# A fused transformer block: ScalarE instead of VectorE writes the row maxima into the queries and scales the gathered expert rows, GpSimd adds them

## The diff under test

ScalarE copies the transposed maxima from PSUM into `QT`, once for each strip's 16 rows, in place of VectorE's addition over all 128 rows; for that the maxima move from rows 48 to 63 of a strip to rows 32 to 47, and the last 16 rows of parts (the second high part of the queries, the low part of the keys) move to rows 48 to 63. The copy gets a signal of its own (`m_in`). The weighing of a gathered tile becomes four scalings on ScalarE, and GpSimd adds the four rows in three additions before the gate.

```diff
 KC = DIM // P
 PAIRS = HEADS // 2
 STRIP = 64
-MROW = 48
+MROW = 32
 OG = 4
 SCALE = HD ** -0.5
 NEG = -1e9
...
         xc_loaded = signals("xc_loaded", 16)
         out_stored = signals("out_stored", 16)
         gateb_loaded = signals("gateb_loaded", 16)
-        summed = signal("summed", TOP_K)
+        summed = signal("summed", 1)
+        added = signal("added", 3)
+        m_in = signal("m_in", PAIRS)
         gated = signal("gated", 1)
...
+            def s_free(b, f):
+
+                if f < 0:
+                    wait(pe, m_in, b, 0)
+                elif f % S_FILLS == S_FILLS - 1:
+                    pe.wait_ge(m_in.sem, m_in.at(b, f // S_FILLS + 1))
+                else:
+                    pe.wait_ge(s_used.sem, s_used.at(b, f // S_FILLS * (S_FILLS - 1) + f % S_FILLS + 1))
+
             def fill_s(b, p, k):
                 f = p * S_FILLS + k
-                wait(pe, s_used, b, f - 1)
+                s_free(b, f - 2)
                 bank = ps_s[:, f % 2, :]
                 if k == S_FILLS - 1:
                     pe.wait_ge(m_ready.sem, m_ready.at(b, p + 1))
...
                 f = h * T_FILLS + k
                 if k == 0 and h % 2 == 0:
-                    pe.wait_ge(s_used.sem, s_used.at(b, (h // 2 + 1) * S_FILLS))
+                    pe.wait_ge(m_in.sem, m_in.at(b, h // 2 + 1))
                 wait(pe, exp_done, b, f - 1)
                 bank = ps_t[:, f % 2, :]
                 p = h // 2
...
                 nc.scalar.activation(probs[:, h % PROB_BUFS, at:at + n], ps_t[:, f % 2, 0:n], ACT.Exp, scale=SCALE)\
                     .then_inc(exp_done.sem, 1)
+            def maxima_in(b, p):
+
+                f = p * S_FILLS + S_FILLS - 1
+                ac.wait_ge(s_filled.sem, s_filled.at(b, f + 1))
+                for i in range(2):
+                    rows = slice(STRIP * i + MROW, STRIP * i + MROW + HD)
+                    ins = copy(QT[rows, p, :], ps_s[rows, f % 2, :])
+                ins.then_inc(m_in.sem, 1)
+
+            def weigh(c, t):
+
+                n = combine_no(c, t)
+                ac.wait_ge(gathered[n % 2].sem, gathered[n % 2].at(n // 2 + 1, 0))
+                w = w_tok[:, PART_OF[c] % 3, tile_in_part(c, t), :]
+                for j in range(TOP_K):
+                    ins = nc.scalar.activation(yg[:, n % 2, j, :], yg[:, n % 2, j, :], ACT.Copy, scale=w[:, j:j + 1])
+                ins.then_inc(summed.sem, 1)
+
             def x_out(q):
                 ac.wait_ge(xt_done.sem, q + 1)
...
                     if slot is not None:
                         slot_b(slot)
                     exps(b, 2 * p + 1, 1)
+                    if p + 1 < PAIRS:
+                        maxima_in(b, p + 1)
                     exps(b, 2 * p + 1, 2)
+                    if b in COMBINE and p >= 4:
+                        weigh(COMBINE[b], p - 4)
                     if p and p % 2 == 0:
                         o_out(b, p // 2 - 1)
                     if p == PROLOGUE_PAIR and b and PART_OF[b] != PART_OF[b - 1]:
...
                 src = work[:, 0, :].rearrange("p (s h d) -> p s h d", s=2, d=HD)
-                for i, (dst, step) in enumerate(((QS, 2), (KS, 1))):
-                    view = dst[:, :, 0:MROW].rearrange("p h (s d) -> p s h d", d=HD)[:, 0:step + 1:step]
+                for i, (dst, step) in enumerate(((QS, 3), (KS, 1))):
+                    view = dst[:, :, :].rearrange("p h (s d) -> p s h d", d=HD)[:, 0:step + 1:step]
                     nc.scalar.activation(view.bitcast(F32R), src[:, i:i + 1].broadcast_to([P, 2, HEADS, HD]), ACT.Copy)\
                         .then_inc(rounded.sem, 1)
...
                     tail_unit(u)
+                if more:
+                    maxima_in(n, 0)
                 k = PART_OF[b]
...
+            maxima_in(0, 0)
             for b in range(BATCH):
                 attention(b)
                 tail(b)
             part_begin(len(PARTS) - 1)
-            for q in range(FIRST_DUO[-1], ALL_DUOS):
-                slot_a(q)
-                slot_b(q)
+
+            def left(s):
+                if 1 <= s <= LEFT_TILES:
+                    weigh(*left_tile(s - 1))
+
+            for i in range(DUOS[-1]):
+                slot_a(FIRST_DUO[-1] + i)
+                slot_b(FIRST_DUO[-1] + i)
+                if i in LEFT_AT:
+                    left(LEFT_AT[i])
             part_end(len(PARTS) - 1)
+            for s in range(EARLY_TILES, LEFT_TILES + 2):
+                left(s)
         @block.vector
...
-            def maxima_in(b, p):
-                f = p * S_FILLS + S_FILLS - 1
-                ve.wait_ge(s_filled.sem, s_filled.at(b, f + 1))
-                tt(QT[:, p, :], ps_s[:, f % 2, :], QT[:, p, :].bitcast(F32), ALU.add).then_inc(s_used.sem, 1)
-
-
...
                 buf = gt[:, q % 2, :, :]
                 u = ps_m[q % 2][:].rearrange("p (j s n) -> p j s n", j=2, s=2)[:, :, 1, :]
                 tt(buf, buf, u, ALU.mult).then_inc(a_done.sem, 1)
-
-            def weigh(c, t):
-
-                n = combine_no(c, t)
-                ve.wait_ge(gathered[n % 2].sem, gathered[n % 2].at(n // 2 + 1, 0))
-                w = w_tok[:, PART_OF[c] % 3, tile_in_part(c, t), :]
-                y = yg[:, n % 2, :, :]
-                ts(y[:, 0, :], y[:, 0, :], w[:, 0:1], None, ALU.mult).then_inc(summed.sem, 1)
-                for j in range(1, TOP_K):
-                    ve.wait_ge(summed.sem, summed.at(n, j))
-                    stt(out=y[:, j, :], in0=y[:, j, :], scalar=w[:, j:j + 1], in1=y[:, j - 1, :], op0=ALU.mult, op1=ALU.add)\
-                        .then_inc(summed.sem, 1)
             def norm1(b, first):
                 if first:
...
                     reds(5)
                     if p + 1 < PAIRS:
                         maxima(b, p + 1)
-                        maxima_in(b, p + 1)
-                    if b in COMBINE and p >= 4:
-                        weigh(COMBINE[b], p - 4)
                     if b < LAST:
                         if p == 2:
...
             def add_stream(c, t):
                 n = combine_no(c, t)
-                y = yg[:, n % 2, TOP_K - 1, :]
+                y = yg[:, n % 2, 0, :]
                 po.wait_ge(summed.sem, summed.at(n + 1, 0))
+                for i, (a, c_) in enumerate(((0, 1), (2, 3), (0, 2))):
+                    if i == 2:
+                        po.wait_ge(added.sem, added.at(n, 2))
+                    po.tensor_tensor(yg[:, n % 2, a, :], yg[:, n % 2, a, :], yg[:, n % 2, c_, :], ALU.add).then_inc(added.sem, 1)
+                po.wait_ge(added.sem, added.at(n, 3))
                 if t == 0:
                     po.wait_ge(gateb_loaded[c % 2].sem, gateb_loaded[c % 2].at(c // 2 + 1, 0))
...
                 wait_apart(po, o_tr, b - 1, TILES, po_passed)
-                po.memset(QS[:, :, MROW:STRIP], 0.0).then_inc(consts_set.sem, 1)
+                po.memset(QS[:, :, MROW:MROW + HD], 0.0).then_inc(consts_set.sem, 1)
                 po.memset(KS[:, :, MROW:MROW + 2], 1.0).then_inc(consts_set.sem, 1)
-                po.memset(KS[:, :, MROW + 2:STRIP], 0.0).then_inc(consts_set.sem, 1)
+                po.memset(KS[:, :, MROW + 2:MROW + HD], 0.0).then_inc(consts_set.sem, 1)
```

More of the change, by code:

```diff
@@ L286, in build @@
         rexp_done = signal("rexp_done", 1)
-        s_used = signal("s_used", PAIRS * S_FILLS)
+        s_used = signal("s_used", PAIRS * (S_FILLS - 1))
         m_high = signal("m_high", PAIRS)
@@ L699, in attention @@
                 if b < LAST:
-                    pe.wait_ge(s_used.sem, s_used.at(b, PAIRS * S_FILLS))
+                    pe.wait_ge(m_in.sem, m_in.at(b, PAIRS))
                     h1_transposes(b + 1)
@@ L1146, in maxima @@
             def maxima(b, p):
-                ve.wait_ge(s_used.sem, s_used.at(b, p * S_FILLS + 6))
+                ve.wait_ge(s_used.sem, s_used.at(b, (p + 1) * (S_FILLS - 1)))
                 wait(ve, s_filled, b, p * S_FILLS)
@@ L1291, in low_qk @@
                 tt(QS[:, :, HD:2 * HD].bitcast(F32R), src[:, 0], QS[:, :, 0:HD], ALU.subtract)
-                tt(KS[:, :, 2 * HD:3 * HD].bitcast(F32R), src[:, 1], KS[:, :, 0:HD], ALU.subtract)\
+                tt(KS[:, :, 3 * HD:4 * HD].bitcast(F32R), src[:, 1], KS[:, :, 0:HD], ALU.subtract)\
                     .then_inc(low_ready.sem, 1)
@@ L1548, in tail @@
                     maxima(n, 0)
-                    maxima_in(n, 0)
                 place_tokens(b)
@@ L1596, in _ @@
             maxima(0, 0)
-            maxima_in(0, 0)
             for b in range(BATCH):
@@ L1602, in _ @@
             table_out(len(PARTS) - 1)
-            def left(s):
-                if 1 <= s <= LEFT_TILES:
-                    weigh(*left_tile(s - 1))
             for i in range(DUOS[-1]):
@@ L1610, in _ @@
                 up(FIRST_DUO[-1] + i)
[L1611 to L1614, removed]
         @block.gpsimd
```

## The program it belongs to

```python
h = _layernorm(x, axis=-1) * (1 + ca) + sa
x = x + ga * attn(h)                       # rope, 16 heads, causal softmax
h = _layernorm(x, axis=-1) * (1 + cb) + sb
combine = route(h)                         # weights w of the top 4 experts of a token
out = 0
for e in range(E):
    y_e = silu(h @ w_gate[e].T) * (h @ w_up[e].T) @ w_down[e].T
    out = out + combine[:, e:e + 1] * y_e
x = x + gb * out
```

## The kernel as it stood

| | us |
|---|---|
| median of 3 executions | 2646.93 |
| lowest, highest | 2644.99, 2650.29 |
| the profiled execution, its own time | 2640.37 |
| its span in the profile | 2638.3 |

### Profiler output for the unedited kernel

The page is one execution under the profiler, slowest core; times in us unless marked ns, Lnnn a source line. Parts: engine busy times, 40 slices in busy tenths (PEclk is TensorE's granted clock), DMA queues, the critical chain, the costliest instruction groups (busy, mean ns, idle before and its releaser), DMA issues. The chain is left out here.

```text
span 2638.3 us, 37491 instructions
## 1 busy us (share of the span) xinstructions
PE 1982.0 (75%) x10384; PEld 1427.8 (54%) x10384; DVE 1455.6 (55%) x4818; ACT 1071.1 (41%) x2162; POOL 937.9 (36%) x1307
## 2 busy tenths in 40 slices
PE   4777787768888888878888887978788787657710
PEld 3555545545656565746556564746556574546610
DVE  3655656574656565574656566575656566513322
ACT  3343434434545453535445353535445353223300
POOL 2113233232221313152433526153442516144467
PEclk9778787878888897979888788969888788889965
DMA  5010101021313131142323232142323222255543
GB/s 179 1 40 33 40 25 48 24 73 48 99 39 99 39 94 51 53 142 73 110 68 106 72 101 84 55 134 73 118 68 98 81 88 88 94 161 181 174 124 115
DMA packets 172248, 224.00 MB, mean 85 GB/s; under 512 B 21872, under 2 KB 151424, under 8 KB 170512
## 3 DMA queue, kind: packets, MB, share of 16 engines
q1 hardware_dynamic: 147472, 154.46, 18.6%
q0 software_dynamic: 24576, 67.14, 7.9%
HBM read 129.16 MB, written 100.75 MB: 87 GB/s over the span
## 5 line engine op out<-in xcount | busy, mean ns | idle before, releaser
L910 ACT ACTIVATE probs<-ps_t 128x512 f32<-128x512 f32 (+1 forms) x768 | 394.4, 527 | 732.7 <-PE ps_t L542 728.2
L1141 DVE CUSTOM_DVE_ANT_0 ps_s<-ps_s,mask 128x512 f32<-128x512 f32 (+3 forms) x1024 | 488.6, 512 | 203.7 <-PE ps_s L529 197.1
L529 PE MATMUL ps_s<-KT,QT 128*128 128x256 f32 (+2 forms) x1024 | 406.0, 445 | 150.5 <-DVE mmax L1141 139.9
L542 PE MATMUL ps_t<-QT,KT 128*128 128x256 f32 (+2 forms) x1024 | 399.9, 440 | 53.9 <-DVE QT L1163 36.6
L1647 POOL DMA_INDIRECT sorted_x<-h_tok,place_u x256 | 255.0, 996 | 465.7 <-DVE place_u L1422 394.3
L529 PEld LDWEIGHTS ps_s<-KT,QT 128*128 128x128 f32 x1024 | 241.4, 247 | 266.6 <-DVE mmax L1141 236.2
L592 PE MATMUL ps_m<-w_exp,hT 128*128 x1280 | 337.2, 410 | 54.5 <-ACT hT L900 46.3
L542 PEld LDWEIGHTS ps_t<-QT,KT 128*128 128x128 f32 x1024 | 236.8, 245 | 130.5 <-DVE QT L1163 90.1
L592 PEld LDWEIGHTS ps_m<-w_exp,hT 128*128 128x128 f32 x1280 | 248.1, 204 | 109.1 <-issue 78.0
L1624 POOL TENSOR_SCALAR_AFFINE_SELECT probs<-probs 128x384 f32<-128x384 f32 x256 | 135.8, 530 | 446.8 <-ACT probs L910 445.9
L1663 POOL DMA_INDIRECT yg<-sorted_y,row_y x256 | 246.5, 963 | 92.7 <-issue 60.3
(11 more groups left out here) (170 smaller groups left out, 2833.9 us busy)
## 6 DMA issues: line engine op xcount, KB each, us to landing
xs<-sorted_x SPq DMA_DIRECT2D x320, 128.0 KB
sorted_y<-ye SPq DMA_DIRECT2D x160, 256.0 KB, 2.1
x_in<-x SPq DMA_DIRECT2D x16, 512.0 KB, 4.4
x<-x SPq DMA_DIRECT2D x16, 512.0 KB, 4.2
x_dram<-x SPq DMA_DIRECT2D x16, 512.0 KB, 5.3
sorted_x<-zeros SPq DMA_DIRECT2D x64, 128.0 KB
xc<-x_dram SPq DMA_DIRECT2D x64, 128.0 KB, 3.2
y<-xc SPq DMA_DIRECT2D x64, 128.0 KB, 1.7
```

Source lines behind the costliest of these rows:

```text
L529: ins = mm(bank[:, at:at + n], QT[:, p, qt * P:(qt + 1) * P], KT[:, h, 0:n], start=True, stop=True)
L542: ins = mm(bank[:, at:at + SEQ - q0], KT[:, h, kt * P:(kt + 1) * P], QT[:, p, q0:SEQ], start=True, stop=True)
L910: nc.scalar.activation(probs[:, h % PROB_BUFS, at:at + n], ps_t[:, f % 2, 0:n], ACT.Exp, scale=SCALE)\
L1141: ins = nc.vector.tensor_tensor_reduce(out=ps_s[:, f % 2, at:at + n], in0=ps_s[:, f % 2, at:at + n], in1=mask[:, SEQ - n:SEQ], scale=1.0, ...
```

## Timing with the edit

Run time went up by 3.2%.

The changed kernel takes 2731.59 us (median; 2727.5 to 2737.01), the kernel before beside it 2645.96 us: a ratio of 1.0325, 95% interval 1.0309 to 1.034. It is slower by about 86 us, and its profiled span is longer by 87.3 us.

What follows compares the result with a forecast made beforehand. The prediction took the attention's handover through the queries and GpSimd's lone work after the last expert tile to decide the time: 2647 + 41 (end) + 15 (attention), about 2702 us, between 2672 and 2735.

Steps and rivals of the forecast that it cites:

- the one for the end: After the last expert tile, GpSimd alone: three more passes of 0.81 us for each of 17 tiles, 41 us.
- the one for everything ahead of it: In the attention: longer handovers, less what VectorE gives back, with the weighing even; a cost of about 15 us.
- The link: Attention handover through the queries: grows by 0.46 us to about 1.15, at five of seven per batch, up to 37 us.
- What VectorE gives back: VectorE, released 0.69 us earlier, returns 1 to 2 us in each batch where the norm holds it up, some 20 us.
- The weighing: Combining batches: VectorE loses 2.0 us on about 24 pairs, against four ScalarE passes of 0.38 us and delayed gathers; even.
- the strongest way to the other side: Attention: 24 weighed pairs regain 48 us in full, TensorE fills the handover gap, time about 2640 us; no chance given.

## Review

### Why the prediction was right, and which part of it was too small

**The direction and the time were right**: 2702 us was forecast, from 2672 to 2735, and 2731.59 measured. It lies 3 us inside the upper bound. Of the two terms, the one for the end (41 us) was sound; the one for everything ahead of it (15 us) was under a third of what came, and that the range still held the sum is luck as much as reasoning.

**Main cause.** Two causes stand behind the 86 us. GpSimd's three additions per tile lengthen the stretch after the last gathered part, in which it works alone, by 35.7 us. Ahead of that stretch about 50 us are lost, most of them because the copy of the maxima on ScalarE lets TensorE run more of its work at the lower of its two clocks: its 10384 matmuls took 2013.4 us in place of 1982.0, 31 us more. With the copy alone they took 36 us more, and the kernel 29; with the weighing and the additions alone they took 1.5 us more. With a filler matmul (one more, its result overwritten) in TensorE's wait for the queries, in both kernels, the same matmuls took 1946.2 us before and 1948.4 after, and the change cost 54 us in place of 86, 36 of them in the last stretch, so that 18 stay ahead of it. That these 18 are waiting time fits the traces, which show TensorE idle for 17 us longer in the tails, the stretches between two batches' attentions.

**The end: 41 us forecast, 35.7 measured.** Seventeen tiles with three more passes of 0.81 us each was the right sum. What it left out is that the last tile had waited 2.25 us for VectorE's weighing, a wait that is gone; and a pass costs 0.76 us on average. With the weighing and the additions alone the kernel took 37 us more than before, 35.9 of them in this stretch.

**The link, from the transposes of the maxima to the first score matmul that needs them: 0.46 us more forecast, 0.49 measured**, in most handovers (two copies of 0.59 us are 1.18 us and not the 1.15 of the forecast). But in the last pair and in pair 3 of most batches with expert slots, ScalarE came late to the copy, and the link grew by 0.9 us; over 128 handovers it is 67 us (212.5 to 279.7), where the forecast counted up to 37.

**What VectorE gives back: some 20 us forecast; more came.** TensorE's waits for row maxima fell from 139.9 to 60.0 us, and with the copy alone to 70.8. In part VectorE is earlier, in part TensorE comes later; these numbers do not part the two. Against them stand 76 us of longer waits for the queries and 25 for ScalarE's exponentials. In the attentions all this evens out: TensorE's idle time there was 235.4 us before and 235.9 after. The attentions became longer by 16.0 us, close to the 15 forecast, but that is luck: all of it is busy time of the same matmuls, which the forecast did not have.

**The weighing was counted as even, and by itself it was.** A pass is 0.498 us long, not the 0.38 that a pass out of PSUM had shown, and yet with weighing and additions moved alone everything ahead of the last stretch changed by 2 us: 12.3 us won in the combining batches' attentions, 9.8 lost in their tails. So the strongest way to the other side, 48 us back from the weighed pairs, came to a quarter. Moved together, copy and weighing cost 20 us more than the two apart; the traces put most of it where ScalarE holds both, in the combining batches' attentions, which win nothing then (550.7 us before, 557.5 after).

**The step that failed: 15 us for all that comes ahead of the last stretch, which measured about 50.** The forecast priced the wait at the handover and took TensorE's speed as fixed, and it put the tails at nothing, which became longer by 32.6 us. In the tail of batch 6 the wait grew from 0.66 to 1.59 us, and the value matmuls behind it from 2.35 to 3.78 us at the lower clock. Over the attentions the mean granted clock fell from 0.754 to 0.736, over the tails of batches 4 to 7 from 0.992 to 0.964. That the waits move the clock, and do not only go with it, is shown for the attentions: a filler that leaves the links as long as they are raised their clock from 0.736 to 0.825 in the changed kernel and cut the loss from 86 to 33 us; it took 37 us off the kernel with the copy alone, but only 22 us off the kernel before, whose waits are shorter. For the tails it is not shown: there the filler left the clock where it was (0.908 without, 0.910 with it). Before the last pair the clock fell to its lower level 81 times in the kernel before, 87 times in the changed one, 90 with the copy alone, and 69 to 72 times in these three with fillers. The Trainium skill, page "TensorE: Matmul & The Clock Gate", section "A second HAM failure mode: psum-queue depth-cycling", tells of a like case in another kernel: short idle times between groups of matmuls, often enough, let the array go back and forth between its clocks, and throughput falls. The traces here fit it, with waits of up to 1.59 us at the handovers (0.67 before) and a clock of about 0.75 in the attentions.

**What stays open.** The filler is a gain for the kernel before as well, so the 32 us are what it gives back beyond that gain, not a measurement of the clock by itself; and as the executions of a kernel with fillers lie 15 to 27 us apart, they are good to some 10 us, by estimate. With fillers in both kernels the change even shortens the attentions (1034.1 to 1020.8 us) and lengthens the tails by 37 us (1096.0 to 1133.3); why the tails lose so much is open in part. And a copy split between ScalarE and VectorE, with links nearly as short as before (225 us in all), still lost 38 us, 26 with fillers in both. Without fillers 23 us of that are longer matmuls and 18 idle time in the attentions, with fillers the idle time alone stays (20 us); what TensorE waits for there was not found.

### What to carry to other kernels

Moving work off a busy engine wins little where it lies on a link between two engines: price the link by what the new engine needs for it (two copies of 0.59 us for one add of 0.69), and by how late that engine comes to it. Where TensorE's clock already moves between its levels (0.754 granted in the attentions before), the loss can lie in slower matmuls and not in the waits: here the idle time of the attentions stayed and the busy time of the same matmuls grew by 15.5 us. So read the granted clock of the stretch before the sum is made, and compare TensorE's busy time for the same matmuls afterwards. A cheap matmul in the wait helps to tell how much of a loss is clock, if the kernel before gets one too: it made that one faster as well, by 22 us.

### What the runs showed of the hardware that was not expected

In the attentions of the kernel before, no wait at a handover was longer than 0.67 us, and the granted clock was 0.754, so that TensorE spent about half of their time at the lower clock. With other waits of nearly the same length (0.44 and 0.48 us), eight expert matmuls behind them took 3.07 and 3.77 us. One matmul of 384 columns in each handover, of 0.44 us on average, made the kernel before faster by 22 us though its result is thrown away.

At 512 elements a row, 16 rows took no less time than more rows: 588 ns against 591 for a copy of 64 rows on ScalarE, 697 ns against 692 for an addition over 128 rows on VectorE.

The changed kernel and the one with the copy alone run the same work in batches 0 to 3, and their attentions there took 243.6 and 237.8 us, with 136 and 119 us at the lower clock: some 6 us of doubt lie on any single stretch of this kernel.
